# Local attention by tiles of 128 tokens instead of chunks of 256, with each block of queries against its own keys only

### Which function is being tuned?

```python
def layer(x):                                # x: 512 x 128, one sequence
    h = shift_tokens(x)                      # last 64 features come from the token before
    q, k, v = split(h @ Wqkv)                # 512 x (3 * heads * 64)
    q = rotary(l2norm(q) * qs, scale)        # l2norm(t) = t / max(|t|, 1e-12), per head
    k = rotary(l2norm(k) * ks, 1 / scale)
    # blocks of w tokens; block b sees blocks b-1 and b:
    # token i sees tokens i-w .. i
    sim = 8 * q_block @ [k_before, k_block].T
    x = x + softmax(sim) @ [v_before, v_block] @ Wo
    a, g = split(layernorm(shift_tokens(x)) @ W1 + b1)     # 341 + 341
    return x + (a * gelu(g)) @ W2 + b2
```

### Which lines change?

- **Items.** The work of both stages is cut into *items*: one tile of 128 tokens of one layer, 4 for each layer, 24 in `l0ffn` and 8 in `l1ffn`. The loop is over *periods* p. In period p, item p goes from its input to the rotated q and k, item p-1 from the turned keys to the exponents, item p-2 from the probabilities to the norm, and item p-3 through the MLP. It runs through the layers without a break.
- **Scores.** A block of w queries meets only its own 2w keys. The results of a tile are packed as 128 rows x 1024 columns in two banks (`SCORES`), for all heads of `l0ffn` at once: 64 matmuls of 32 queries x 64 keys. In `l1ffn`: 16 of 64 queries x 128 keys. So there is one maximum, one sum, one product with the reciprocal and 8 transposes per item. The exponents are 16 per item in `l0ffn` (64 columns each) and 8 in `l1ffn` (128 columns).
- **Values.** They are computed once per token (`vn`). A second copy `vs`, moved by w rows, is made by DMAs that SP starts; a block's matmul takes one of the two. In `l0ffn` it is 64 matmuls with 64 columns of values and 32 columns of probabilities; in `l1ffn` 16 with 64 columns of probabilities.
- **1/length.** ACT's root and the reciprocal are gone. DVE bounds the squared length, makes a first guess by integer arithmetic on the bits, and improves it twice: 8 small instructions for q and k together. A constant factor of the method is in the rotary tables. The norm of the MLP takes its root on POOL (`pow`).
- **Tables** are scaled for each tile (one instruction on POOL) rather than for each layer.
- **Loads** of the weights are put between the DMAs of the values in SP's list.

The core of the diff (steps whose code only changed its indices are left out):

```diff
+        for i in range(ITEMS):
+            l, t = divmod(i, NT)
+            sp.wait_ge(*V.at(i, "values"))
+            sp.dma_start(vs[WIN:P, i % 2, :], vn[0:P - WIN, i % 3, :]).then_inc(moved[i % 2], 16)
+            if t > 0:
+                sp.dma_start(vs[0:WIN, i % 2, :], vn[P - WIN:P, (i - 1) % 3, :]).then_inc(moved[i % 2], 16)
...
-            for h in range(8):
-                o = h % 4 * P
-                nc.scalar.activation(pr[0:QT, n % 4, h, :], ps[0:QT, 2 * (n % 2) + h // 4, o:o + P], ACT.Exp,
-                                     bias=nm[0:QT, n % 4, h:h + 1]).then_inc(*A(i, "exp", n, h))
+            for g in range(GROUPS):
+                last = nc.scalar.activation(pr[:, i % 2, g * SPAN:(g + 1) * SPAN], s[:, g * SPAN:(g + 1) * SPAN],
+                                            ACT.Exp, bias=nm[:, i % 2, g:g + 1])
...
+            nc.vector.tensor_scalar(v, v, 1e-24, None, ALU.max).then_inc(*V(i, "n2_bound"))
+            nc.vector.tensor_scalar(y.bitcast(I32), v.bitcast(I32), -0.5, ROOT_SEED, ALU.mult, ALU.add).then_inc(*V(i, "seed"))
+            for k, c in enumerate(ROOT_STEPS):
+                nc.vector.tensor_tensor(w, y, y, ALU.mult).then_inc(*V(i, "y2", k))
+                nc.vector.tensor_tensor(w, w, v, ALU.mult).then_inc(*V(i, "xy2", k))
+                nc.vector.scalar_tensor_tensor(out=y, in0=w, scalar=-c, in1=y, op0=ALU.add, op1=ALU.mult).then_inc(
...
-            for h in range(8):
-                r, c, o = h % 2 * E, 4 * g + h // 2, h // 2 * P
-                product = nc.tensor.matmul(ps[0:nq[j], 2 * (n % 2) + h % 2, o:o + nk[j]],
-                                           qT[r:r + E, c, QT * j:QT * j + nq[j]],
-                                           kT[r:r + E, c, at:at + nk[j]],
-                                           start=False, stop=True, skip_group_check=True)
+            for s in range(4):
+                for w in range(W):
+                    for half in range(W):
+                        for j in range(2):
+                            for r in range(2):
+                                b = r ^ half
+                                c = s + 4 * b if W == 2 else s
+                                row, at = 64 * half + WIN * j, (2 * w + j) * WIN
+                                last = nc.tensor.matmul(
+                                    ps[row:row + WIN, SCORES + b, s * P + w * SPAN:s * P + (w + 1) * SPAN],
+                                    qT[r * E:(r + 1) * E, i % 2, c, at:at + WIN],
+                                    kT[r * E:(r + 1) * E, c, t * P + at:t * P + at + SPAN],
+                                    start=False, stop=True, skip_group_check=True)
...
+            for c in range(CH):
+                for j in range(2):
+                    for w in range(W):
+                        for r in range(2):
+                            slab, row = (c, (r ^ (c // 4)) * 64 + WIN * j) if W == 2 else (4 * r + c, WIN * j)
+                            keys, n = slice(w * SPAN, (w + 1) * SPAN), P // W
+                            v = vn[keys, i % 3] if j else vs[keys, i % 2]
+                            last = nc.tensor.matmul(ps[r * E:(r + 1) * E, O + w, c * n + WIN * j:c * n + WIN * (j + 1)],
+                                                    v[:, (2 * c + r) * E:(2 * c + r + 1) * E],
+                                                    pT[keys, i % 2, slab, row:row + WIN], start=True, stop=True)
...
```

More of the change, by code:

```diff
@@ L308, in fill_constants, with load @@
     return dict(gpsimd=pool)
+def load(nc, C, sp, name, over):
+    if over is not None:
+        sp.wait_ge(*C.ends[over])
+    at = PLACE[name]
+    sp.dma_start(C.weights[:, at:at + width(name)], C.d[name]).then_inc(C.loaded[name], 16)
 def load_all(nc, C):
@@ L314, in sync @@
         sp.dma_start(C.x[:, :, :], C.d["x"].rearrange("(t p) d -> p t d", p=P)).then_inc(C.x_loaded, 16)
-        for name, over in LOADS:
-            if over is not None:
-                sp.wait_ge(*C.ends[over])
-            at = PLACE[name]
-            sp.dma_start(C.weights[:, at:at + width(name)], C.d[name]).then_inc(C.loaded[name], 16)
+        for name, over in LOADS["start"]:
+            load(nc, C, sp, name, over)
     return dict(sync=sync)
@@ new lines, in dve @@
+        for x in range(3):
+            split(x)
+        eng.wait_ge(filled, FILLED)
+        for p in range(ITEMS + 3):
+            if exists(p):
+                rest_of_input(p)
+            if exists(p - 1):
+                keep_values(p - 1)
+            if exists(p - 3):
+                hidden(p - 3)
+            if exists(p):
+                cosines(p, 0)
+                sines(p, 0)
+                squared_length(p, 0)
+                squared_length(p, 1)
+                cosines(p, 1)
+                over_length(p)
+            if exists(p - 1):
+                maximum(p - 1)
+            if exists(p - 2):
+                add_attention(p - 2)
+            if exists(p):
+                sines(p, 1)
+            if exists(p - 2):
+                moments(p - 2)
+                normalise(p - 2)
+            if exists(p - 3):
+                add_mlp(p - 3)
+            if exists(p - 1):
+                sums(p - 1)
@@ L1105, in pe @@
     def pe(eng):
         def turn_input(i):
-            if i >= NC:
-                eng.wait_ge(*V.at(i - NC, "y"))
-            if i >= 1 and AHEAD - 1 >= 4:
-                eng.wait_ge(*A.at(i - 1, "aoT", AHEAD - 5))
-            for t in range(CT):
-                product = nc.tensor.transpose(ps[:, 6, t * P:(t + 1) * P], C.y[:, tile(i, t), :], C.ident[:, :])
-            product.then_inc(*PE(i, "yT"))
-        def in_passes(out, i, at, n, col):
-            for k, (part, w) in enumerate(((1, upper), (0, upper), (0, lower))):
-                product = nc.tensor.matmul(out, hT[:, part, at:at + n], w[:, col:col + 512], start=(k == 0), stop=(k == 2))
-            return product
@@ new lines, in turn_input, with project @@
+            nc.tensor.transpose(ps[:, YT, 0:P], C.y[:, i % NT, :], C.ident[:, :]).then_inc(*PE(i, "yT"))
+        def project(i, x):
+            l, at = i // NT, i % NT * P
+            if begins(i):
+                eng.wait_ge(*(G if l else V).at(l, "split", x))
+            for hf in range(HALVES):
+                col = x * INNER + hf * 512
+                for k, (part, w) in enumerate(((1, upper), (0, upper), (0, lower))):
+                    last = nc.tensor.matmul(C.bank((Q, K, VALUES)[x] + hf), hT[:, part, at:at + P], w[:, col:col + 512],
+                                            start=(k == 0), stop=(k == 2))
+            last.then_inc(*PE(i, "qkv", x))
@@ L1214, in shift_tokens, with mix_heads @@
+        def mix_heads(i):
+            wo = layers[i // NT]["wo"]
+            if begins(i):
+                eng.wait_ge(*loaded(f"rest_{i // NT}"))
+            eng.wait_ge(*A.at(i, "aoT"))
+            for c in range(CH):
+                last = nc.tensor.matmul(ps[:, MIX, 0:P], aoT[:, i % 2, c, :], wo[:, c, :], start=(c == 0), stop=(c == CH - 1))
+            last.then_inc(*PE(i, "mix"))
         def shift_tokens(i):
-            first, end = tile(i, 0), tile(i, CT)
-            before = max(first - 1, 0)
+            t = i % NT
+            o = ps[:, SHIFTED, 0:P]
```

867 lines of the change are left out of this document (369 added, 498 removed).

### What does the profiler show before the change?

One profiled execution on the slowest core, in us unless ns is written; L12 is line 12 of the kernel. 1 busy time (PEld: TensorE's weight loads), 2 busy tenths in 40 slices (PEclk: granted clock), 3 DMA queues, 4 the chain that ended last, 5 costly groups with the idle time before them and its releaser, 6 DMA issues. The chain is left out here.

```text
span 1341.5 us, 21207 instructions; the slowest of 8 cores (1321.5 to 1341.5 us)
## 1 busy us (share of the span) xinstructions
PE 1069.0 (80%) x8001; PEld 804.9 (60%) x8001; DVE 908.5 (68%) x1779; ACT 710.8 (53%) x1716; POOL 650.9 (49%) x450
## 2 busy tenths in 40 slices
PE   6996388898899898899899779678887885875842
PEld 4774256666667667667666546546665664653632
DVE  3664477877877877787787264365665467679867
ACT  3442267777777687687676346355556350221221
POOL 1440656946936936946855135443642041738000
PEclk8898589999999999999999789868889897887975
DMA  6001100100110100100000040100000300000000
GB/s 208 1 2 36 49 1 1 50 33 1 50 33 1 50 33 1 50 33 1 1 2 1 0 135 1 62 1 1 1 1 1 138 0 0 18 1 0 0 1 8
DMA packets 4612, 34.00 MB, mean 25 GB/s; under 512 B 416, under 2 KB 1440, under 8 KB 2080
## 3 DMA queue, kind: packets, MB, share of 16 engines
q1 hardware_dynamic: 4512, 32.64, 7.1%
HBM read 32.38 MB, written 0.26 MB: 24 GB/s over the span
## 5 line engine op out<-in xcount | busy, mean ns | idle before, releaser
L796 POOL TENSOR_TENSOR l0ffn_pr<-l0ffn_pr,l0ffn_rec 96x1024 f32<-96x1024 f32 x72 | 136.5, 1896 | 181.7 <-DVE l0ffn_rec L1010 181.7
L844 ACT ACTIVATE l0ffn_pr<-ps,l0ffn_negmax 96x128 f32<-96x128 f32 x576 | 155.1, 379 | 34.5 <-DVE l0ffn_negmax L1004 33.9
L1119 PE MATMUL ps<-l0ffn_wqkv_upper,l0ffn_hT 128*128 128x512 f32 (+1 forms) x336 | 118.6, 435 | 36.7 <-DVE l0ffn_r L990 13.9
L780 POOL TENSOR_TENSOR l0ffn_rq<-l0ffn_rq,l0ffn_r 128x1024 f32<-128x1024 f32 x48 | 114.9, 2393 | 22.5 <-DVE l0ffn_r L990 22.5
L1004 DVE TENSOR_REDUCE l0ffn_negmax<-ps 96x8 f32<-96x1024 f32 x72 | 86.5, 1202 | 13.2 <-PE ps L1174 11.9
L1008 DVE TENSOR_REDUCE l0ffn_sm<-l0ffn_pr 96x8 f32<-96x1024 f32 x72 | 87.0, 1209 | 9.4 <-ACT l0ffn_pr L844 9.0
L787 POOL TENSOR_TENSOR l0ffn_rq<-l0ffn_rq,l0ffn_rn 128x1024 f32<-128x1024 f32 x48 | 91.4, 1904 | 3.8
L1119 PEld LDWEIGHTS ps<-l0ffn_wqkv_upper,l0ffn_hT 128*128 128x128 f32 (+1 forms) x336 | 54.7, 190 | 58.5 <-issue 25.3
L1174 PEld LDWEIGHTS ps<-l0ffn_kT,l0ffn_qT 64*96 64x96 f32 (+1 forms) x1152 | 60.7, 152 | 31.3 <-issue 31.3
L1184 PE MATMUL ps<-ident,l0ffn_pr 128*128 128x128 f32 x576 | 78.6, 280 | 0.0
L1174 PE MATMUL ps<-l0ffn_kT,l0ffn_qT 64*96 64x128 f32 (+1 forms) x1152 | 75.7, 271 | 0.0
(11 more groups left out here) (465 smaller groups left out, 2752.3 us busy)
## 6 DMA issues: line engine op xcount, KB each, us to landing
weights<-in_l0ffn_qkv SPq DMA_DIRECT2D x6, 1600.0 KB, 7.2
weights<-in_l0ffn_rest SPq DMA_DIRECT2D x6, 1049.0 KB, 4.9
weights<-in_l2ffn SPq DMA_DIRECT2D x1, 2288.0 KB, 10.6
weights<-in_l3attn SPq DMA_DIRECT2D x1, 2209.0 KB, 15.5
weights<-in_l2attn SPq DMA_DIRECT2D x1, 1990.0 KB, 10.8
weights<-in_l0attn SPq DMA_DIRECT2D x1, 1712.0 KB, 10.2
weights<-in_l1ffn_qkv SPq DMA_DIRECT2D x2, 832.0 KB, 12.4
weights<-in_l1ffn_rest SPq DMA_DIRECT2D x2, 793.0 KB, 14.7
```

What stands on the lines that cost most here:

```text
L780: nc.gpsimd.tensor_tensor(rq[:, u], rq[:, u], r2[:, u % 2], ALU.add).then_inc(*G(i, "rot", u))
L796: nc.gpsimd.tensor_tensor(pr[0:QT, n % 4], pr[0:QT, n % 4], rec[0:QT, n % 4, :].unsqueeze(2).to_broadcast([QT, 8, P]), ALU.mult).then_inc( ...
L844: nc.scalar.activation(pr[0:QT, n % 4, h, :], ps[0:QT, 2 * (n % 2) + h // 4, o:o + P], ACT.Exp, bias=nm[0:QT, n % 4, h:h + 1]).then_inc(*A ...
L1119: product = nc.tensor.matmul(out, hT[:, part, at:at + n], w[:, col:col + 512], start=(k == 0), stop=(k == 2))
```

### What were the times without the change?

| | |
|---|---|
| timed runs | 1342.68, 1350.88 and 1386.94 us; median 1350.88 |
| the profiled execution | span 1341.5 us on core 0 (the eight cores: 1321.5 to 1341.5) |
| PE busy | 1069.0 us, 80% |
| DVE busy | 908.5 us, 68% |
| ACT busy | 710.8 us, 53% |
| POOL busy | 650.9 us, 49% |
| DMA | mean 25 GB/s |

### Did it help?

The edit saved 10.9% of the run time.

The changed kernel takes 1197.26 us (median of 6 runs, 1191.68 to 1241.36), the kernel before 1341.6 on the same chips (6 runs, 1338.72 to 1386.94). The ratio is 0.891 (95% 0.888 to 0.894). Forecast were 1212 us and 0.898. In some executions of any of these kernels one half of the chip runs slower (here the two of 1234.85 and 1241.36 us), and the ratios leave those out.

What follows compares the result with a forecast made beforehand. PE was taken as the bound, with the chain through all engines. From 1341.5 us, l0ffn loses 97 and l1ffn 39: span 1205, ratio 0.898, 1213 on the 1350.88 median; 1212 was said, range 1155 to 1300 (8 in 10).

Steps and rivals of the forecast that it cites:

- 13, 17, 20: Start of l0ffn: the first three periods, which fill the pipeline, take 13, 17 and 20 us, before 20 periods of 21.2.
- 128 x 0.031 = 4.0: PE in l0ffn: an item's 64 scores are 128 records, 0.031 us from start to start, 4.0 us together.
- 3.0 for the value products: PE in l0ffn: an item's 64 value products, 128 records, take 3.0 us, from a possible 2.6 to 4.0.
- deeper overlap: Rival, chance 0.1: over two small matmuls run together in l0ffn, PE and chain lose 3.5 us per item; kernel 1145 us.
- The two rules of the Trainium skill: Small matmuls in l0ffn: free sizes 1 and 60 take equal time, value products 4.0 us; 62 ns per MATMUL, 15.9 per item.
- PE's 19.7: PE's summed work per l0ffn item, 19.7 us, just under the chain of a period.
- Hidden: DMA copies of the values, wanted some 25 us after their start, cost no time; all DMA engines 6% busy in the stage.
- lies in the slack of both: Layer's end: splitting the weights on ACT and POOL fits in their slack of 6 us per period or more.
- The chain of 20.5: l0ffn period: the dependent steps through all engines, from one sum on DVE to the next, take 20.5 us; 21.2 taken.
- an engine other than PE and the chain above: Sign of being wrong: the period follows another engine than PE and the forecast's chain of dependent steps through the engines.
- 50 + 58: Sign of being wrong: the pipeline's drain and fill are longer than 50 + 58 us.
- the rival of matmuls that don't overlap: Rival, chance 0.1: small matmuls in l0ffn cost 0.058 us each, 187 us more, kernel 1400; 0.050 loses the whole 137 gain.

Runs made afterwards that it cites:

- Experiment 1: Changed kernel with the 64 scores of an l0ffn item reordered so that four neighbours in a row use the same place in PE's array: ratio 0.912.
- Experiment 6: Changed kernel with the keys' projection moved between value products and scores, and ACT squaring the keys after keeping the turned ones: ratio 0.938, 64 us more.
- experiment 3: Changed kernel with the mask of an l0ffn item written five times instead of once, 8 more matmuls of 512 columns in 16 instructions: ratio 0.889.
- experiment 5: Changed kernel with loads of later l0ffn weights cut to 16 columns, same instructions, other output: ratio 0.875 (0.865 to 0.885) in the second of two runs.
- experiment 7: Changed kernel with the split of the weights at a layer's end put elsewhere in ACT's and POOL's lists, keys in two halves: ratio 0.879, 16 us less.
- experiment 2: Changed kernel with the 64 value products of each l0ffn item made twice, 256 more PE instructions per item: ratio 0.946, 74 us more.
- experiment 4: Changed kernel with operands of scores and value products in bf16, 256 instead of 512 PE instructions per item: 1170.58 us in its profiled run, no ratio.

### Why was the prediction right, and where it was not?

The forecast was 15 us too high, and the time lies in its range. Some 8 of the 15 come from the median of the kernel before that it was scaled on (1350.88, against 1341.6 with this result). The gains of the two stages came out as forecast within some 3 and 4 us, but inside a stage and inside a period it was right for partly wrong reasons: steps that failed one way and the other nearly cancel, and that they do is luck.

- **The terms by stage** held roughly (forecast, then measured): a period of `l0ffn` 21.2 and 20.0 to 20.6; behind its last input 58 and 62.3, in `l1ffn` 45 and 44.8; the shorter fills 7 and 6.7 (140.3 for 147.0), in `l1ffn` 6 and 7.0 (5.2 for 12.2). The first three periods of `l0ffn`, "13, 17, 20", are 17.2, 17.9 and 20.7 on core 4: 5.8 us too long, as the 20 behind them are 12.2 too short. In `l1ffn` the first two are 23.6 for 19.5, and the last five 14.5 each for 15.8.
- **"128 x 0.031 = 4.0" for the scores and 3.0 for the value products failed.** They are 0.010 and 0.015 per record, 1.75 and 2.0 us without the standstill. The step took the distance of products in two places of the array for those in eight and four. The rival "deeper overlap" named just this, and its 3.5 us less of PE came true (19.7 to 16.2), though its 1145 us did not. Experiment 1 gives 0.033, near the forecast's 0.031, once neighbours take one place. The two rules of the Trainium skill cited there, "TensorEngine Tiling (Array Packing)", Performance Considerations, and "TensorE: Matmul & The Clock Gate", Part 2, point the other way, to 4.0 for the products and 15.9 for both; the trace disagrees with either, at 2.0 and 3.75.
- **"PE's 19.7" as a bound failed with it.** PE is busy 16.2 in a clean period, and 17.4 is what DVE's list allows: 15.0 of work, 1.48 of waiting for Gelu and 0.67 for POOL's power. Its maximum starts right behind the last small step (412.20, 412.31), though the scores ended before that (411.57). Experiment 6 shows it from the other side. PE isn't far behind: with its standstill of 1.03 it has little to spare, and the 1.7 us of experiment 3 make a clean period 0.8 longer.
- **"Hidden", as "all DMA engines are 6% busy"**: nobody waits for the values' copies or the weights, as said. But the weight loads do cost some 20 us, through the packets of instructions that arrive later (experiment 5). The step asked only who waits for the data.
- **That the split of the weights "lies in the slack of both" failed.** POOL and ACT have the slack; DVE pays, 16 us in all (experiment 7).
- **The chain of 20.5 at every period** did not hold in a clean one. Its terms were too long where the small matmuls stand (7.0, measured 4.8 with the standstill); the power took 0.55 and not 1.03.
- **Clock near 1.0 in `l0ffn`**: 0.90. On core 4 it is 1.00 in ten of the 20 periods, 0.80 to 0.92 in the other ten, and 0.70 to 0.83 in the first three. **PE busy 90%**: 434.5/536.2 = 81%.
- **The signs that it named for being wrong**: a score record costs 0.010, not over 0.04. But a clean period follows DVE's list, "an engine other than PE and the chain above", and fill and drain are 55.8 + 62.3, longer than the "50 + 58". By these two signs its mechanism failed, though its time didn't.
- In the rival of matmuls that don't overlap, 256 x 24 x 0.023 is 141 and not 137; nothing hangs on it.

So a clean period is 17.4 where 21.2 were forecast, and PE's standstills with the lower clock behind them, and DVE's waits at a layer's end, give 2.6 to 3.2 of these 3.8 us back. That PE's standstills are waits for its instructions rests on their number (experiments 2, 3 and 4), on the moments at which the packets land, and on the queue's row of the page, 91 packets of 16 KB and 65 with half the small instructions:

```profile
q8 instruction: 91, 1.49, 0.5%
```
```profile
q8 instruction: 65, 1.06, 0.4%
```

The 65 are also what the kernel before has, with some 16000 instructions of PE for the 22900 of now.

What stays open: how a weight load delays these packets, and why PE goes on only some 1.4 us after one has landed. How much the values' copies would save if left out was not tried. Nor did a run undo the small blocks or the items by themselves, so how much of the 143 us of the two stages is due to which of them is not measured.

### What carries over to other kernels?

Count instructions as well as time: where a row of small matmuls runs at 0.010 to 0.015 us each, PE can use its instructions up faster than they arrive. "Issue" in the idle time of PE is the sign, and packets of kind "instruction" that land just before it goes on confirm it. Put long matmuls between, use fewer passes, or move large loads away from the row (the last was not tried). Neighbours in different places of the array cost a third of neighbours in the same. When a mean period is longer than its best, list the periods one by one and see which item they belong to: here two causes, of 16 and over 20 us, came out of the pattern of four items per layer. And when a forecast comes true, look at its signs too: this one had the time right and the limit of a period wrong.
